# A four-layer transformer kernel: the two middle axes of the DRAM scratch for layer 0's query and key heads swapped

### What does this kernel compute?

```python
def _L0_attn_ref(x, wq, wk, wv, wo):
    B, T, C = x.shape                      # 4, 256, 512
    n_head = 32
    h = C // n_head                        # 16
    def proj(w):
        y = jnp.einsum('btc,dc->btd', x, w)
        return y.reshape(B, T, n_head, h).transpose(0, 2, 1, 3)
    q, k, v = (proj(wq), proj(wk), proj(wv))
    q = _apply_rope(q, sin, cos)
    k = _apply_rope(k, sin, cos)
    scores = jnp.einsum('bnth,bnsh->bnts', q, k) * (1.0 / math.sqrt(h))
    scores = jnp.where(causal, scores, -jnp.inf)
    attn = jax.nn.softmax(scores, axis=-1)
    out = jnp.einsum('bnts,bnsh->bnth', attn, v)
    out = out.transpose(0, 2, 1, 3).reshape(B, T, C)
    return jnp.einsum('btc,dc->btd', out, wo)
...
x = x + _L0_attn_ref(xn, ...) + _L0_ffn_ref(xn, ...)
```

### Which lines change?

The scratch keeps its size and what is stored in it. Its axes (pair of heads, row within the pair) become (row within the pair, pair of heads). The write of a tile takes its DRAM side in the order pair, row, (part, token) as a pattern of 4 by 32 by 2048 elements, where it was one of 128 by 2048 elements; the SBUF side stays at 128 partitions by 2048 elements. The reads drop their rearrangement: they run over the same rows, pairs and tokens in the same order, and the pairs of one row now lie 8 KB apart in DRAM, where they lay 256 KB apart.

```diff
-        head_dram = nc.dram_tensor("head_scratch", (2, QC, PAIRS, ST, 2, TOK), F32).ap()
+        head_dram = nc.dram_tensor("head_scratch", (2, QC, ST, PAIRS, 2, TOK), F32).ap()
...
-            sp.dma_start(head_dram["kq".index(kind), c].rearrange("j r x t -> (j r) (x t)"),
+            sp.dma_start(head_dram["kq".index(kind), c].rearrange("r j x t -> j r (x t)"),
                          stage[:, i % 2].rearrange("p x t -> p (x t)").bitcast(F32)).then_inc(stage_out[i % 2].sem, 16)
...
-                k, q = (head_dram[x, c, :, :, :, at(half)].rearrange("j r x t -> r j x t") for x in range(2))
+                k, q = (head_dram[x, c, :, :, :, at(half)] for x in range(2))
                 qs, ks = unit_qs[slot], unit_ks[slot]
                 for x, part in enumerate((0, 1, 0)):
                     sp.dma_start(qs[x * ST:(x + 1) * ST, :, :].bitcast(F32), q[:, :, part, :]).then_inc(unit_in[slot].sem, 16)
```

### What did one profiled run look like?

How to read it: one execution, slowest core, us unless ns; L and a number is a source line. 1 busy time by engine, 2 the same in 40 slices (tenths; PEclk the granted TensorE clock), 3 DMA queues, 4 the chain that set the end, 5 groups by cost and what they waited for, 6 DMA issues and landing times. The chain is left out here.

```text
span 2804.0 us, 42466 instructions
## 1 busy us (share of the span) xinstructions
PE 2589.1 (92%) x15248; PEld 2071.9 (74%) x15248; DVE 1448.5 (52%) x2183; ACT 1084.9 (39%) x2074; POOL 904.8 (32%) x569
## 2 busy tenths in 40 slices
PE   4899989889979989999999989999999989999898
PEld 2677757668756757778888868888888858877576
DVE  5444766442255642224444447887777762211464
ACT  3331435343144524313333345545445433413452
POOL 3120620134530032204444445555455513320000
PEclk8999999999999999999999989999999999999999
DMA  2311277551323201014444332222222201110510
GB/s 71 44 27 46 106 147 96 31 35 41 42 60 82 39 31 38 29 40 135 146 145 143 127 105 83 90 82 82 81 67 73 79 16 41 34 48 29 106 46 31
DMA packets 246539, 195.88 MB, mean 70 GB/s; under 512 B 108236, under 2 KB 190036, under 8 KB 245394
## 3 DMA queue, kind: packets, MB, share of 16 engines
q1 hardware_dynamic: 246418, 194.22, 28.8%
HBM read 129.43 MB, written 44.04 MB: 62 GB/s over the span
## 5 line engine op out<-in xcount | busy, mean ns | idle before, releaser
L517 PE MATMUL banks<-xn_hi,w_hi 128*128 128x512 f32 x1488 | 599.1, 403 | 24.8 <-DVE xn_lo L703 10.5
L517 PE MATMUL banks<-xn_hi,w_lo 128*128 128x512 f32 x1488 | 588.1, 395 | 0.0
L517 PE MATMUL banks<-xn_lo,w_hi 128*128 128x512 f32 x1488 | 587.5, 395 | 0.0
L517 PEld LDWEIGHTS banks<-xn_hi,w_hi 128*128 128x128 f32 x1488 | 284.6, 191 | 88.2 <-POOL xn_lo L703 15.2
L517 PEld LDWEIGHTS banks<-xn_hi,w_lo 128*128 128x128 f32 x1488 | 284.1, 191 | 61.4
L517 PEld LDWEIGHTS banks<-xn_lo,w_hi 128*128 128x128 f32 x1488 | 285.3, 192 | 56.2
L505 DVE TENSOR_TENSOR w_lo<-banks,w_hi 128x512 fp32r<-128x512 f32 (+4 forms) x164 | 100.8, 624 | 368.0 <-ACT w_hi L497 363.7
L851 POOL TENSOR_TENSOR h_lo<-sgf,h_hi 128x512 fp32r<-128x512 f32 (+1 forms) x94 | 121.0, 1288 | 402.0 <-ACT h_hi L814 402.0
L2078 POOL TENSOR_TENSOR qk_raw<-qk_raw,rms 128x1024 f32<-128x1024 f32 x64 | 160.1, 2502 | 268.4 <-DMA qk_raw<-qk_scratch 255.2
L1678 POOL TENSOR_TENSOR ssq<-ssq,sq 128x512 f32<-128x512 f32 x128 | 165.2, 1290 | 186.6 <-ACT sq L1649 186.6
L1666 DVE TENSOR_SCALAR raw<-banks,cols 128x512 f32<-128x512 f32 x128 | 103.7, 810 | 183.5 <-ACT sq L1649 183.5
(11 more groups left out here) (239 smaller groups left out, 5572.2 us busy)
## 6 DMA issues: line engine op xcount, KB each, us to landing
qk_scratch<-raw SPq DMA_DIRECT2D x64, 512.0 KB, 3.0
qk_raw<-qk_scratch SPq DMA_DIRECT2D x64, 512.0 KB, 3.8
nat<-in_L_ffn_w SPq DMA_DIRECT2D x60, 256.0 KB, 2.6
head_scratch<-stage SPq DMA_DIRECT2D x8, 1024.0 KB, 3.9
st_qs<-st_hi SPq DMA_DIRECT2D x64, 128.0 KB, 2.6
nat<-in_L_attn_Wq SPq DMA_DIRECT2D x32, 256.0 KB, 3.2
nat<-in_L_attn_Wk SPq DMA_DIRECT2D x32, 256.0 KB, 3.4
nat<-in_L_attn_Wv SPq DMA_DIRECT2D x32, 256.0 KB, 3.6
```

Of the source, the lines that this page charges most:

```text
L517: mm = nc.tensor.matmul(to[half][:, :], w[0:n, j, k * P:(k + 1) * P], r, start=first and k == 0 and x == 0, stop=last and k == len(rows) - ...
```

### How fast was the old version?

| | |
|---|---|
| time of the profiled execution | 2805.8 us |
| span in the profile | 2804.0 us |
| TensorE matmul busy | 2589.1 us, 92% |
| VectorE busy | 1448.5 us, 52% |
| ScalarE busy | 1084.9 us, 39% |
| GpSimd busy | 904.8 us, 32% |
| mean granted clock of TensorE | 0.965 |
| bytes moved by DMA | 195.88 MB |
| packets of the hardware-driven DMA queue | 28.8% of 16 DMA engines' span |

### Did it help?

New time over old: 1.0124, so slower.

The changed kernel takes 2839.26 us, median of 4 runs (2836.03 to 2843.67), against 2805.0 us for the kernel before (2802.71 to 2807.49, 4 runs): a ratio of 1.0124, 95% interval 1.0103 to 1.0143, or 34 us more.

The account below looks back on a forecast made before the run. The prediction took the tile writes, on 4 of 16 DMA engines at 10.1 us per tile, to replace VectorE's 7.0 us pace; 30 us later, less about 2 us of slack, gave 2805.8 + 28 = 2834 us, range 2805 to 2848.

Parts of the forecast that it names:

- The write is dealt by its outer dimension: Staging tile's write to DRAM: outer dimension falls from 128 to 4, so 4 of the 16 DMA engines carry it.
- the lowest-numbered engines are taken: Writes to the scratch: always the same 4 engines carry them, the lowest-numbered, by the Trainium skill; no row tested it.
- 10.1 us per tile: Writing of the eight tiles: a tile's stretch costs 40 engine-us, nearly all the 1 MB write; on 4 engines 10.1 us.
- Longer than VectorE's 7.0 us: Writing of the eight tiles: 10.1 us per tile is above the 7.0 us at which VectorE paces them.
- Two staging tiles cannot hide it: Staging tiles before the write: two are too few to hide the longer writes, so ScalarE waits for a landing.
- The last write ends 30 us later, at 396 instead of 366 us: Last of eight writes: ends near 313.3 + 1.5 + 8 x 10.1 = 396 us, where it was about 366 us.
- The first reads queue behind the last writes: First unit's reads share those engines' queues behind the write, so the scores start the same 30 us later, less slack.
- about 2 us of slack: Start of the scores: about 2 us is taken off the 30 us by which it moves.
- The attention gives nothing back: Attention behind the writes: it is TensorE's and recovers none of the delay, so 2805.8 + 28 = 2834 us.
- The reads: Reads of the scratch: the change moves no byte more; the rival case has them keep their 2 KB runs.
- 28 predicted, 34 measured: Whole kernel: 28 us added to 2805.8 us, giving 2834 us; slower was given 0.80.
- The rival of the prediction: Write of a tile: 8 KB runs spread over all 16 engines, landing in 3.9 us, time 2806 us; same 0.15, faster 0.05.

### Why was the prediction right?

The main cause is that each 1 MB write of a staging tile to DRAM ran on 4 of the 16 DMA engines, because the changed pattern, 4 by 32 by 2048 elements, has an outer dimension of 4. A tile then took 10.06 us, where VectorE had paced it at 7.8 us, and the first reads of the attention waited for the same engines. With a gap between the blocks of the old layout, so that only the write's pattern became 4 by 32 (the gap kernel), the kernel took 2839.75 us, as the changed kernel's 2839.26; with the new layout but four writes per tile, each with an outer dimension of 32, it took 2807.69 us, as the kernel before (ratio 0.9999, 0.9978 to 1.002).

- **The write is dealt by its outer dimension.** Foreseen, and shown: the DMA share during the writes is 0.25 with an outer dimension of 4 (changed kernel and gap kernel alike) and 0.43 to 0.47 with 8; and the landing of a write raises its semaphore in 4 increments with an outer dimension of 4, in 8 with 8 and in 16 with 128, beside one early increment in the first two cases. By the Trainium skill, page "DMA: Bandwidth & Descriptors", section "Why a DMA increments its semaphore by 16 and not by 1", the number of engines is the largest up to 16 that divides the slowest dimension of both sides, as the instruction carries it. The shares and the increments agree. That the lowest-numbered engines are taken is not seen by number, but two writes in flight together stay at 0.24 to 0.26 in the steady stretches, so they used the same four.
- **10.1 us per tile.** This was 40 engine-us (the time of the 16 DMA engines added up) for a tile, divided by 4; measured 10.06 us on average and 9.8 us in the steady part. It was right for 4 engines, but the division does not hold in general: on 8 engines it gives 5 us, and the measured share and rate, 0.45 at 137 GB/s, make 6.9 us.
- **Longer than VectorE's 7.0 us.** The conclusion was right, but 7.0 us is a mean of seven intervals between the writes, six of about 7.8 us and a last one of 2.5 us. The steady pace that the writes had to meet was 7.8 us.
- **Two staging tiles cannot hide it.** Right: ScalarE waited 49.6 us for landings, VectorE was busy 22.4 of 39 us from 341 to 380 us, where it had been busy 42 of 42 us from 320 to 362 us, and the last write was issued at 381.6 instead of 362.4 us.
- **The last write ends 30 us later, at 396 instead of 366 us.** Measured 398.6 instead of 367.6 us, 31.0 us later.
- **The first reads queue behind the last writes.** Right: from the first read's issue to the first score matmul it took 24.6 instead of 14.4 us. By their semaphore increments, twelve engines had finished the nine reads of the first unit (an eighth of the attention) by 393.7 us, and four only at 406.7 us, 8.1 us after the last write had landed. The start of the scores moved from 377.3 to 406.8 us, 29.5 us, which is 1.5 us less than the end of the writes. The prediction had taken off about 2 us of slack, for which it gave no source.
- **The attention gives nothing back.** Right: first and last score matmul are both 29.5 us late.
- **The reads.** The prediction kept them as they were. In fact the new axes let the compiler merge the DRAM side of the query reads into 128 rows of 2 KB, and the key reads landed in 5.8 instead of 7.5 us (median). It bought nothing that can be measured: with the old reads and the slow write (the gap kernel) the time is the same 2840 us, and with the new reads and four writes per tile it is that of the kernel before. Most reads are made a unit ahead, while TensorE works on another.
- **28 predicted, 34 measured.** 29.5 us of it are accounted for by the start of the scores. The span of the profiled execution grew by 39.8 us, and what it lost beyond 29.5 us it lost in the attention of layer 2, which no kernel here touches: there the first scaling of `qk_raw` came 26.2 us later than before and the last one 39.8 us later. The span between the two was 606.3 us before and 619.9 after, but also 613.3 us in a kernel whose write compiled to the instruction of the kernel before, 609.3 in the gap kernel and 597.2 with the outer dimension of 8. The kernel before alone spread from 2795.82 to 2817.34 us over 25 runs. So the 5 us beyond 29.5 have the size of the spread; that they are nothing else is not shown. The gap kernel, too, was 37 us slower than the kernel before beside it, with its first score matmul 31.5 us later in its profiled execution.

The rival of the prediction was that 8 KB runs are spread over all 16 engines whatever the pattern. It is excluded by the share of 0.25 and the four increments. A second rival, that rows 32 KB apart are slow, is excluded by the kernel with four writes, which put the rows at the same places in 2807.69 us. A third, that any pattern which does not merge costs this much, is excluded by the kernel with gaps and an outer dimension of 8, 2809.91 us.

### What carries over to other kernels?

When a layout is changed, look at the slowest dimension of both sides of each DMA in the compiled instruction: a rearrangement that merges, because its blocks lie end to end, costs nothing, and one that leaves an outer dimension of 4 leaves 12 of 16 engines idle. Ask then whether the longer transfer still fits into the pace of the buffers behind it: 10.06 us against a pace of 7.8 us cost 1.2% of the whole kernel, while on 8 engines the writes kept the pace, and the later landing of the last one and the first reads behind it cost 0.26%. If the layout is wanted, cut the transfer into several, each with its rows as the outer dimension; here that gave all of it back.

### What did the runs show of the hardware?

- The rate of one busy DMA engine was not a constant. Rate by busy share of 16 engines: 150 GB/s at 0.36 for one write of 128 rows per tile is 26 GB/s for an engine; 107 GB/s at 0.25 with an outer dimension of 4 is 27; 137 GB/s at 0.45 with one of 8 is 19; 150 GB/s at 0.64 with four writes of 256 KB each is 15. Why is open.
- The semaphore increments of a DMA in the trace told how many engines carried it: 16 for a write of 128 rows, 4 and 8 later ones, beside an early one, for outer dimensions of 4 and 8.
- SyncE needed longer to issue a DMA whose two sides are split differently: 518 ns (4 by 32 against 128) and 573 ns (8 by 16) against 320 ns for the write, and a median of 594 against 426 ns for the key reads, whose 64 merged rows stand against 16 by 4. It cost nothing that can be measured here: with the reads that are slower to issue and four writes per tile the first score matmul came at 377.5 us, against 377.3 us before.
